# Second layer as one software pipeline over all 32 pieces, with GpSimd taking the group norm and half of the squares

### What does this kernel compute?

```python
def _ln(x, g, b):
    mu = jnp.mean(x, axis=-1, keepdims=True)
    var = jnp.mean(jnp.square(x - mu), axis=-1, keepdims=True)
    return (x - mu) * jax.lax.rsqrt(var + EPS) * g + b

t = _ln(t, ln0_g, ln0_b)
y1 = _ln(t, ln1_g, ln1_b)
att = jnp.einsum('btc,oc->bto', jax.nn.sigmoid(y1) * y1, W_out)
t = t + att
y2 = _ln(t, ln2_g, ln2_b)
wht = jnp.einsum('btc,oc->bto', y2, W_whiten)
k = jnp.square(jax.nn.relu(jnp.einsum('btc,hc->bth', wht, W_key)))
kv = jnp.einsum('bth,ch->btc', k, W_value)
r = jax.nn.sigmoid(jnp.einsum('btc,oc->bto', wht, W_recep))
t = t + r * kv
```

### What was edited?

The loop over images and its two stages go; one stage takes the 32 pieces of all images in 38 turns. In a turn every engine works on up to six pieces at different steps: group norm and first layer norm of piece i, second norm of i-1, silu and attention of i-2, third norm of i-3, feed part of i-5, output of i-6. Whole-image buffers become rings, the input image is held three times over, and loads of later images are issued ahead. The statistics of the next image are taken within the turns of the current one. GpSimd applies the group norm to one piece at a time, squares the odd feed rows, and adds t twice and the gated value to the input. The odd rows' relu goes from ScalarE to VectorE; the even rows' square multiplies the relu with the key product in PSUM. The Abs of the first sigmoid becomes a minimum on VectorE. Key products have two banks instead of four, and the value product one instead of two. The list of instructions is unrolled over all turns.

```diff
     HB = 4
+    IMAGES = 3
+    T_RING = 8
+    RING = 4
...
-        x = sb("x", [C, L])
-        xn = sb("xn", [C, L])
-        t = sb("t", [C, L])
-        y = sb("y", [C, L])
-        sq = sb("sq", [C, L])
-        rstd = sb("rstd", [C, L])
-        sig = sb("sig", [C, L])
-        hidden = sb("hidden", [C, 2 * HB, BANK])
+        x = sb("x", [C, IMAGES, L])
+        xg = sb("xg", [C, 2, BANK])
+        t = sb("t", [C, T_RING, BANK])
+        y = sb("y", [C, RING, BANK])
+        z = sb("z", [C, RING, BANK])
+        sq = sb("sq", [C, 3, 2, BANK])
+        rstd = sb("rstd", [C, 3, 2, BANK])
+        sig_y = sb("sig_y", [C, 2, BANK])
+        sig_r = sb("sig_r", [C, 2, BANK])
+        hidden = sb("hidden", [C, 2, HB, BANK])
+        gated = sb("gated", [C, 2, BANK])
...
+        CEN, VAR, ATT, RECEP, KEY, VALUE = 0, 2, 3, 4, 5, 7
+        P = B * NCH
+        LAGS = (0, 1, 3)
+        SILU, ATTEND, FEED, OUT = 2, 2, 5, 6
+        turns = range(P + OUT)
+        STEPS = 5
+        norm_order = [(n, i - lag) for i in turns for n, lag in enumerate(LAGS) if 0 <= i - lag < P]
+        norm_at = {what: at for at, what in enumerate(norm_order)}
...
+                def load(b):
+                    if b >= 1:
+                        for q in range(QUARTERS):
+                            sp.wait_ge(st[f"x_loaded_{q}"], 16 * b)
+                    if b >= IMAGES:
+                        sp.wait_ge(st["stored"], 16 * QUARTERS * (b - IMAGES + 1))
                     for q in range(QUARTERS):
-                        sp.wait_ge(st["out"], (q + 1) * NCH // QUARTERS)
-                        sp.dma_start(x_out[bass.ts(b, C), quarter(q)], x[:, quarter(q)]).then_inc(st["stored"], 16)
-                    sp.wait_ge(st["stored"], 16 * QUARTERS)
-            st.end()
-
-        with nc.Fori(0, B) as b:
-            attend_stage(b)
-            feed_stage(b)
+                        sp.dma_start(x[:, b % IMAGES, quarter(q)], x_in[b * C:(b + 1) * C, quarter(q)])\
+                          .then_inc(st[f"x_loaded_{q}"], 16)
...
+            @block.gpsimd
+            def _(pool):
+                def group_norm_piece(p):
+                    b = p // NCH
+                    pool.wait_ge(st["gn_act"], 2 * (b + 1))
+                    if p >= 2:
+                        pool.wait_ge(st["centred_0"], p - 1)
+                    pool.tensor_scalar(ring(xg, p, 2), x_piece(p), mv[:, b % 2, 2:3], mv[:, b % 2, 6:7],
+                                       ALU.subtract, ALU.mult).then_inc(st["xg"], 1)
+
+                def square_odd(p, j):
+                    h = hidden[:, p % 2, j, :]
+                    pool.wait_ge(st["relu_odd"], (HB * p + j) // 2 + 1)
+                    pool.tensor_tensor(h, h, h, ALU.mult).then_inc(st["sq_odd"], 1)
+
+                def add_t(p):
+                    pool.wait_ge(st["added"], p + 1)
+                    pool.wait_ge(st["xg"], p + 1)
+                    for n in range(2):
+                        if n == 1:
+                            pool.wait_ge(st["twice"], 2 * p + 1)
+                        pool.tensor_tensor(x_piece(p), x_piece(p), ring(t, p, T_RING), ALU.add)\
+                            .then_inc(st["twice"], 1)
+
+                def add_gated(p):
+                    pool.wait_ge(st["twice"], 2 * p + 2)
+                    pool.wait_ge(st["gated"], p + 1)
+                    pool.tensor_tensor(x_piece(p), x_piece(p), ring(gated, p, 2), ALU.add).then_inc(st["out"], 1)
+
+                group_norm_piece(0)
+                for i in turns:
+                    if inside(i - OUT):
+                        add_gated(i - OUT)
+                    if inside(i - FEED):
+                        square_odd(i - FEED, 1)
+                    if inside(i + 1):
+                        group_norm_piece(i + 1)
+                    if inside(i - FEED):
+                        square_odd(i - FEED, 3)
+                        add_t(i - FEED)
+
...
+                def centre_of(n, p):
+                    at = norm_at[n, p]
+                    if at >= 2:
+                        before, old = norm_order[at - 2]
+                        pe.wait_ge(st[f"scaled_{before}"], old + 1)
+                    if n == 0:
+                        pe.wait_ge(st["xg"], p + 1)
+                    elif n == 1:
+                        pe.wait_ge(st["normed_0"], p + 1)
+                    else:
+                        pe.wait_ge(st["added"], p + 1)
+                    pe.matmul(cen(n, p), centre[:, :], source(n, p), start=True, stop=True)\
+                      .then_inc(st[f"centred_{n}"], 1)
...
+                def key(p, j):
+                    at = HB * p + j
+                    pe.wait_ge(st["normed_2"], p + 1)
+                    if at >= 2:
+                        pe.wait_ge(st["relu_odd" if j % 2 else "sq_even"], at // 2)
+                    pe.matmul(banks[:, KEY + at % 2, :], key_comb[:, j * C:(j + 1) * C], ring(z, p, RING),
+                              start=True, stop=True).then_inc(st["key"], 1)
+
...
+                def values(p):
+                    for j in range(HB):
+                        pe.wait_ge(st["sq_odd" if j % 2 else "sq_even"], (HB * p + j) // 2 + 1)
+                        if j == 0 and p >= 1:
+                            pe.wait_ge(st["gated"], p)
+                        last = pe.matmul(banks[:, VALUE, :], w_value[:, j, :], hidden[:, p % 2, j, :],
+                                         start=(j == 0), stop=(j == HB - 1))
+                    last.then_inc(st["value"], 1)
...
+                group_mean(0, -1)
+                group_var(0, -1)
+                for i in turns:
+                    f, k = i - FEED, i - ATTEND
+                    if inside(i):
+                        centre_of(0, i)
+                    if inside(f):
+                        key(f, 0)
+                    if inside(i):
+                        var_of(0, i)
+                    if inside(f):
+                        key(f, 1)
+                    if inside(i - 1):
+                        centre_of(1, i - 1)
+                    if inside(f):
+                        key(f, 2)
+                    if gn_image(i, 5) is not None:
+                        group_mean(gn_image(i, 5), f)
+                    if gn_image(i, 6) is not None:
+                        group_var(gn_image(i, 6), f)
+                    if inside(i - 1):
+                        var_of(1, i - 1)
+                    if inside(f):
+                        key(f, 3)
+                    if inside(k):
+                        attend(k)
+                    if inside(i - 3):
+                        centre_of(2, i - 3)
+                    if inside(f):
+                        recep(f, i)
+                    if inside(i - 3):
+                        var_of(2, i - 3)
+                    if inside(f):
+                        values(f)
+
...
+                def relu_even(p, j):
+                    act.wait_ge(st["key"], HB * p + j + 1)
+                    if p >= 2:
+                        act.wait_ge(st["value"], p - 1)
+                    act.activation(hidden[:, p % 2, j, :], banks[:, KEY, :], ACT.Relu).then_inc(st["relu_even"], 1)
...
+                act.preload_act_table_set(TABLES)
+                group_root(0)
+                for i in turns:
+                    f, k = i - FEED, i - SILU
+                    if inside(k):
+                        y_exp(k)
+                    if inside(i):
+                        square(0, i)
+                    if inside(k):
+                        y_log(k)
+                    if inside(f):
+                        relu_even(f, 0)
+                    if inside(i):
+                        inverse_root(0, i)
+                    if inside(k):
+                        y_sig(k)
+                    if inside(i - 1):
+                        square(1, i - 1)
+                    if inside(f):
+                        relu_even(f, 2)
+                    if gn_image(i, 6) is not None:
+                        group_root(gn_image(i, 6))
+                    if inside(i - 1):
+                        inverse_root(1, i - 1)
+                    if inside(i - 3):
+                        square(2, i - 3)
+                    if inside(f):
+                        r_log(f)
+                    if inside(i - 3):
+                        inverse_root(2, i - 3)
+                    if inside(f):
+                        r_sig(f)
+
...
+                def square_even(p, j):
+                    h = hidden[:, p % 2, j, :]
+                    dve.wait_ge(st["relu_even"], (HB * p + j) // 2 + 1)
+                    dve.tensor_tensor(h, h, banks[:, KEY, :], ALU.mult).then_inc(st["sq_even"], 1)
+
+                def relu_odd(p, j):
+                    dve.wait_ge(st["key"], HB * p + j + 1)
+                    if p >= 2:
+                        dve.wait_ge(st["value"], p - 1)
```

(281 more changed lines are left out.)

68 lines of the change are left out of this document (removed).

### What did one profiled run look like?

How to read it: one execution, slowest core, us unless ns; L and a number is a source line. 1 busy time by engine, 2 the same in 40 slices (tenths; PEclk the granted TensorE clock), 3 DMA queues, 4 the chain that set the end, 5 groups by cost and what they waited for, 6 DMA issues and landing times. The chain is left out here.

```text
span 11821.2 us, 127103 instructions
## 1 busy us (share of the span) xinstructions
PE 9697.8 (82%) x40424; PEld 4940.6 (42%) x40424; DVE 8726.5 (74%) x6806; ACT 6307.3 (53%) x12188; POOL 7101.7 (60%) x3732
## 2 busy tenths in 40 slices
PE   7887887788787788788778878777798988979997
PEld 3443443343343344344334334322333333329997
DVE  6996996898899699699699789855585766661112
ACT  4775774776676477577377577655343433330000
POOL 3994993897797399499289689700273645540000
PEclk8998998899999899899899999888898989889998
DMA  3664663564565366466366466500232232320001
GB/s 122 216 212 141 216 212 111 205 212 168 189 214 192 124 213 214 144 216 214 103 209 215 154 204 216 185 15 28 74 95 86 80 100 81 99 94 3 2 2 58
DMA packets 519464, 1665.85 MB, mean 141 GB/s; under 512 B 72976, under 2 KB 110832, under 8 KB 517368
## 3 DMA queue, kind: packets, MB, share of 16 engines
q1 hardware_dynamic: 463448, 1505.83, 37.6%
q0 software_dynamic: 55296, 151.07, 4.3%
HBM read 1542.11 MB, written 114.31 MB: 140 GB/s over the span
## 5 line engine op out<-in xcount | busy, mean ns | idle before, releaser
L1025 POOL TENSOR_TENSOR s_prod<-s_hs,s_cs 128x1024 f32<-128x1024 f32 x2048 | 4777.2, 2368 | 224.1 <-PE p_banks L829 139.4
L829 PE MATMUL p_banks<-s_prod,s_ident 128*128 128x512 f32 x8192 | 3878.5, 611 | 6.4 <-POOL s_prod L1025 6.0
L1712 POOL DMA_INDIRECT s_corners<-corner_table,s_index x1152 | 1176.9, 1022 | 1723.8 <-issue 1200.4
L829 PEld LDWEIGHTS p_banks<-s_prod,s_ident 128*128 128x128 f32 x8192 | 1551.4, 198 | 1538.4 <-issue 1432.6
L884 ACT ACTIVATE p_banks<-s_work,s_a_neg 128x1024 f32<-128x1024 f32 x1408 | 1563.5, 1110 | 905.3 <-DVE s_hs L999 893.9
L999 DVE TENSOR_TENSOR_SCAN s_hs<-p_banks,s_carry,s_dbu 128x1024 f32<-128x1024 f32 x768 | 1781.9, 2339 | 0.0
L906 ACT ACTIVATE s_gate<-s_gate,s_b_cols 128x128 f32<-128x128 f32 x5120 | 1616.2, 386 | 0.3
L1017 POOL TENSOR_TENSOR s_dbu_pool<-s_dbu_pool,s_work 128x1024 f32<-128x1024 f32 x384 | 907.7, 2364 | 764.3 <-DVE s_work L976 764.3
L960 DVE TENSOR_TENSOR s_dbu<-s_work,p_banks 128x1024 f32<-128x1024 f32 x1024 | 1228.4, 1200 | 47.1 <-PE p_banks L771 46.4
L999 DVE TENSOR_TENSOR_SCAN s_hs<-s_gate,s_carry,p_banks 128x1024 f32<-128x1024 f32 x480 | 1125.6, 2345 | 34.8 <-issue 31.4
L771 PE MATMUL p_banks<-s_split,s_select 96*128 96x512 bf16 x2048 | 650.3, 400 | 560.0 <-DVE s_work L950 479.9
(11 more groups left out here) (256 smaller groups left out, 12279.5 us busy)
## 6 DMA issues: line engine op xcount, KB each, us to landing
s_cs<-bc_rows SPq DMA_DIRECT2D x2048, 512.0 KB, 4.4
s_dbu_pool<-bc_rows SPq DMA_DIRECT2D x384, 512.0 KB
s_split<-bc_parts SPq DMA_DIRECT2D x384, 64.0 KB, 3.5
s_x<-x_after_layer SPq DMA_DIRECT2D x48, 512.0 KB, 5.9
s_corners<-corner_table,s_index POOLq DMA_INDIRECT x1152
corner_table<-s_corners SPq DMA_DIRECT2D x8, 2178.0 KB
s_u<-x SPq DMA_DIRECT2D x32, 512.0 KB, 5.9
gate_kept<-s_gate SPq DMA_DIRECT2D x32, 512.0 KB, 2.6
```

The lines of the kernel that those rows point to most:

```text
L829: last = pe.matmul(y_ps[:, j, :], ident[:, :], prod[:, s % PROD_BUFS, half_of(j)], start=(n == 0), stop=(n == N - 1))
L1025: pool.tensor_tensor(prod[:, s % PROD_BUFS, :], hs[:, s % STATES, :], cs[:, s % C_BUFS, :], ALU.mult)\
L1712: pool.indirect_dma_start(out=corners[:, t % CORNER_BUFS, k, :], out_offset=None, in_=table[:, :], in_offset=bass.IndirectOffsetOnAxis(ap= ...
```

### How long did it take before?

| | before |
|---|---|
| measured time, median of 3 | 11828.84 us |
| the profiled execution, its own time | 11822.86 us |
| its span in the trace | 11821.2 us |
| TensorE busy, whole span | 9697.8 us (82%) |
| VectorE busy, whole span | 8726.5 us (74%) |
| ScalarE busy, whole span | 6307.3 us (53%) |
| GpSimd busy, whole span | 7101.7 us (60%) |
| mean of a GpSimd product, 128x1024 f32 with f32 (line 1025, first layer) | 2368 ns |

### Did it help?

The edit saved 1.6% of the run time.

| | before | after |
|---|---|---|
| measured time, median | 11831.74 us (4 runs) | 11643.33 us (4 runs, 11639.64 to 11648.08) |
| ratio, 95% interval | | 0.9843 (0.9831 to 0.9854) |
| the profiled execution, its own time | 11822.86 us | 11644.83 us |
| its span | 11821.2 us | 11643.2 us |
| second layer, first load to last store | 698.4 us | 502.4 us |

The change saves 188 us, 1.6%. The forecast was 11658 us, in a range of 11610 to 11730 us.

A forecast was written before the change was run, and what follows sets the result against it. No engine was taken to bound the layer before, TensorE the turn after; full turns 400, filling 45, draining 50, gate and store 7, head 16, stalls 9 make 527 instead of 698 us, so 11658 us, between 11610 and 11730.

The forecast's parts named there:

- A full turn is set by TensorE: Second layer after the change: TensorE's 13.8 us of products set each turn, taken as 14.8 us; 27 full turns, 400 us.
- the allowance for a reduced clock: Full turns: a granted clock not always full, with small gaps at variance products, puts the turn at 14.8 us, not 13.8.
- the 527 us forecast for it: Second layer after the change: sum of turns, filling, draining, last gate and store, head and stalls, instead of 698 us.
- Five filling turns, 45 us: Start of the single pipeline: five filling turns of some 9 us, with one chain through a norm, 45 us.
- Draining, last gate and store, 57 us: End of the second layer: five draining turns of 10 us, 50 us, and the last gate and store, 7 us.
- Head, 16 us: Start of the second layer: the head of the first image, the one head of four that stays, takes 16 us.
- Three stalls for group statistics, 9 us: Within the second layer's pipeline: three stalls for group statistics add 9 us.
- No engine is the bound where the change acts: Second layer before: 21.8 us per piece, products fill only 13.8 us of TensorE; the rest is handovers, barriers and heads.
- GpSimd's share, about 7 us in a turn: GpSimd in each turn: five operations of half the page's 2368 ns and one scaling, about 7 us.
- The strongest way to a slower time: Waits through single banks and GpSimd's squares set the turn: gain gone above 20.5 us, 22 us gives about 11870; slower 0.04.

### Why was the prediction right in the time, and where its account of the kernel before failed?

The main cause: the 32 pieces now run through one pipeline that fills and drains once, and not once for each of four images, and the heads of the later three images are hidden in it, while TensorE works without a gap in between. In the second layer, heads, filling and draining fell from 201 to 44 us, 158 of the 196 us that this layer lost; the turn itself gave 38 us, 32 times 1.2 us (15.53 us before, in two turns of 7.80 and 7.73 us; 14.33 us after). When only the draining between images was put back, the kernel took 11750.6 us, and 107 us of the gain of 188 were lost again.

The lengths in the traces show what the other 50 of the 158 us are. Before, TensorE had nothing but two tiny products for 21.5 to 21.8 us between two images, during the last gate and store, the barrier, the load and the group statistics; with the pipeline drained between images it stood still for 4.4 us, so the three hidden heads are worth 3 x 17.2 = 51.6 us. Filling and draining took some 30 us for an image before, in two stages, and 31 us in that run, in one: joining the two stages of an image gave nothing there. The 38 us of the turn come from norm and feed work in one turn and from the moved operations together. The relu of the odd rows, the square out of PSUM and the minimum in place of Abs were not put back one by one, so their share of these 38 us stays open.

Point by point:

- A full turn is set by TensorE: right. It was busy 373.7 of 374.5 us, and with two of the 16 products of a piece left out the turn fell from 14.33 to 13.07 us. Forecast was 14.8 us; the allowance for a reduced clock was not needed, as the granted clock was 1.00 throughout the full turns (0.83 in the norm stage of the first image before). This is 27 x 0.47 = 13 us of the 25 us by which the layer came out below the 527 us forecast for it.
- Five filling turns, 45 us: 45.6 us measured. Draining, last gate and store, 57 us: 55.6 us. Head, 16 us: 14.4 us.
- Three stalls for group statistics, 9 us: not there. The turns with statistics last 14.3 us like the others; only the first full turn, 15.2 us, is longer. This is most of the rest. That the time missed by only 15 us is partly luck: the whole kernel lost 188 us where its second layer lost 196, which nothing in the forecast foresaw.
- No engine is the bound where the change acts; beside 13.8 us of products a piece's 21.8 us are handovers between engines, barriers and heads: this step failed. It spread the layer's 698 us over 32 pieces and had no term for filling and draining. In the feed stage TensorE was already the bound, with turns of 7.73 us for nine products and no gap, and in a full turn of the norm stage seven products, 6.0 us at 0.86 us each, stood in 7.80 us. The pace was 15.5 us; what lay above it was filling and draining, 122 us, and heads, 79 us. The sum came out all the same, since it priced the kernel after term by term and took only the layer's length from before.
- GpSimd's share, about 7 us in a turn: 8.6 us measured, the scaling of the group norm 2.12 us of it, still far under the turn. With group norm and odd squares back on VectorE the kernel took 11660.5 us, 17 us more; its second layer took 27 us more, 14 of them in longer filling turns and 13 in full turns. So this half of the change is a small part of the gain.
- The strongest way to a slower time, a circle of waits with turns above 20.5 us: it did not come. By the forecast's own terms as they stand, 127 us beside 27 full turns, the gain would be gone at about 21.2 us and a turn of 22 us would give about 11850 us, so its 20.5 and 11870 us do not come out of its sum. Something near it exists. With the norms and the feed part of an image kept apart, the same lists need 10.9 and 8.6 us for a piece, and the kernel took 11864.4 us, slower than before. So these lists are better than the ones before only when both kinds of work stand in one turn, 14.33 us, and each fills the other's waits.

The choice of engine for the group norm can be held against the Trainium skill (GPSIMD Engine Reference, Engine selection), which puts two-input operations at about twice VectorE's time on GpSimd and one-input ones at roughly line rate. The squares and additions agree: 1.26 to 1.31 us against 0.69 us. The scaling by two values per partition does not: 2.12 us against 0.54 us on VectorE. The measurement decides; it cost nothing here because GpSimd had the time.

### What carries over to other kernels?

Before a stage's time is divided by its pieces, read the distance of two turns in steady state from the timeline; the difference to the mean was filling, draining and heads here (15.5 of 21.8 us were pace), and it asks for another cure (one pipeline across outer passes) than a slow turn does. When the bounding engine's timeline has no gap, price the new turn by that engine's work; here 13.8 us of products stood against a turn of 14.33 us. Moving work to an idle engine is worth little where the engine relieved was not the bound, but a list of its own let that work run ahead while the pipeline filled (45.6 us against 60 us).

### What was not expected of the hardware?

GpSimd's tensor_scalar with two per-partition operands on 128x512 f32 took 2119 ns, although it reads one full input less than the tensor_tensor of the same size, which took 1261 to 1308 ns:

```profile
L1306 POOL TENSOR_TENSOR s_hidden<-s_hidden 128x512 f32<-128x512 f32 x64 | 80.7, 1261 | 141.0 <-DVE s_hidden L1560 141.0
L1300 POOL TENSOR_SCALAR s_xg<-s_x,s_mv 128x512 f32<-128x512 f32 x32 | 67.8, 2119 | 101.1 <-ACT s_mv L1498 84.3 <-PE p_banks L1347 16.8
```

With group norm and squares on VectorE, VectorE's log-sigmoid operation stretched from 684 to 1010 ns on average between 7800 and 8080 us, while its other two-input operations kept to 0.68 to 0.75 us; it runs while GpSimd adds t to the image, and those additions took 1439 ns instead of 1295. The one-input scaling of t stretched too, from 486 to 584 ns. The Trainium skill (Trainium Architecture — The Big Picture, What this means for kernel authors) says that these two engines share a port pair in SBUF under an exclusive lock. The stretched operations fit this, but no run took the overlap away, so the cause is not shown.
